# A fused attention and feed-forward block: the output projection of a half batch in two steps of two token tiles instead of four steps of one

## The chip, the core and the metric

The kernel is one launch on one core of a Trainium2 chip. The metric is the device time of the launch in microseconds (us), the median of three runs. The core has a matrix engine (TensorE, "PE" in the profile; its weight loads are "PEld"), a vector engine (VectorE, "DVE"), a scalar engine (ScalarE, "ACT"), GpSimd ("POOL"), and SyncE ("SP"), whose only work here is to issue transfers. Each engine runs its own list of instructions in order. The engines meet at semaphores alone.

## What is computed

The input is x with 8 batches of 1024 tokens and 256 columns. The reference, cut to what matters:

```python
h = layernorm(x)
q, k, v = h @ Wq, h @ Wk, h @ Wv             # 16 query heads of 16 columns, 4 key/value heads
q, k = rope(q), rope(k)
p = softmax(q k^T / sqrt(256))               # 1024 x 1024 for each of the 16 heads
a = (p @ v, heads side by side) @ Wo         # the output projection that the change moves
x = x + layernorm(a)
x = x + layernorm(layernorm(x) @ ternary(W)^T * alpha + bias)
```

## The kernel before

The work is cut into 16 half batches (b, qc) of 512 query tokens, and each half batch into 32 steps (STEPS). A step handles one key/value head of the four (g) and one tile of 128 keys (kt). In each step the four query heads of the group have their scores made against the key tile, exponentiated, and multiplied with the values of an earlier step. At the same time the row maxima of a later group are found from a second, separate product of queries and keys.

In the order of TensorE, one step is a loop over i = 0 to 3:

- `maxima` (L1142): half a unit of scores for the row maxima into the PSUM tile `smax`. The matmuls at i = 0 and 1 fill side 1, those at i = 2 and 3 fill side 0; a side filled is one "unit", and there are two units in a step. A unit may only be written when VectorE has read the unit two before it (`max_read`).
- the scores matmul (L1204) into a slot of `ring`, a ring of three PSUM banks. A slot may only be written when ScalarE has read what stood in it three jobs before (`ring_read`). It uses the other rows of the array, and runs beside the matmul of `maxima`.
- behind i = 1, the `projections` of the step, if it has any: each job of the tables PRO, PRO1 and EPI takes one slot of the ring too.
- `values` (L1164), the product of probabilities and values, for the step two before (LAG). In a step without a projection it comes in two parts of 256 columns (behind i = 1 and i = 3); in a step with a matrix projection it comes in one part of 512 columns behind i = 3. `values_at` decides that.

ScalarE goes through the ring in the same order: `activation(Exp)` (L1023) for a score, a scaled copy for a projection. VectorE takes the two maxima of a step (`reduce_max`, L1518, a reduction of 128x1024 each). Between the two, and behind the second, it does the `bn_stats` of the three layer norms, by the steps in X_MOM, A_MOM, Y_MOM and F_MOM. How many of them go between the two is told by ROOM: one for a kind of projection that makes the step long on TensorE. What is left over comes behind the second maximum.

The epilogue of a half batch (output projection, layer norm, feed-forward layer, layer norm) runs inside the 32 steps of the next half batch, one step later than its table says (`behind` = 1). The fifteen half batches with scores and an epilogue therefore run their output projection, the jobs WO of EPI, in steps 9, 10, 11 and 12, one tile of 128 tokens in each. A job is six matmuls of 256 columns (L1365; the operands are split into two 16-bit parts, and three of the four products are used, over two halves of the contraction), and ScalarE then copies 128x256 into `act` (line L996). The `bn_stats` of the first two tiles (L1497) lies in step 11 between the two maxima (A_BETWEEN), that of the last two in step 12, behind the second maximum. GpSimd then takes over: mean, variance and root (L325, L326, L469), normalisation (L483) and the residual sum (L587), queued at step 13. The `bn_stats` on the sum (L1504) lie in steps 16 and 17.

Other names in the text: at step 10 ScalarE also copies the finished heads out of PSUM (`read_heads`, L1094), which it does in steps 2, 10, 18 and 26; `high_max` (L1035) and `split_max` (L1532) prepare the maxima of a group, in steps 4, 12, 20 and 28; in step 13 TensorE turns them (job MT, L1274), one more slot of the ring. Jobs named Q are query projections of six matmuls of 512 columns; jobs named FF are the feed-forward layer, two tiles in one job, with eight matmuls of 256 columns and one copy of 128x512 (L1083). The last half batch has no scores beside it; its epilogue has a table of its own (EPI_ALONE).

Of the kernel before, what the change touches and what calls it, by code (L numbers as in the profile page):

```python
# [37 lines left out]
P = 128  # L38
B, S, D = 8, 1024, 256
# [6 lines left out]
ST = HALF // P  # L46
# [40 lines left out]
PRO1_ALONE = {21: [("V", 0), ("V", 1)], 22: [("V", 2), ("V", 3)],   # L87
              25: [("Q", 1, 0)], 26: [("Q", 1, 1)]}

EPI = {8: [("WO", 0, 1)], 9: [("WO", 1, 1)], 10: [("WO", 2, 1)], 11: [("WO", 3, 1)],  # L90
       20: [("HT", 0)], 22: [("HT", 1)], 25: [("FF", 0, 2)], 27: [("FF", 2, 2)]}
EPI_ALONE = {8: [("WO", 0, 1)], 9: [("WO", 1, 1)], 10: [("WO", 2, 1)], 11: [("WO", 3, 1)],
             20: [("HT", 0), ("HT", 1)],
# [1 line left out]


X_MOM_FIRST, X_MOM_SECOND, X_MOM = (1, 3, 5, 7), (21, 21, 24, 24), (16, 17, 26, 31)
A_MOM, Y_MOM, F_MOM = (10, 11), (15, 16), (27, 30)
A_BETWEEN = {10: 1}


INVERT, SPREAD, SCALED = {22: 0, 4: -1}, {22: 0, 4: -1}, {25: 0, 7: -1}
# [10 lines left out]
XT_TILES = 2  # L113
KEY_ROWS, QUERY_ROWS = 24, 29
NORM_OUT, ROOT_OUT, SCALE_OUT, PART_OUT = 3 - LEAD, 6 - LEAD, -3, -2
ROOM = {"Q": 1, "K": 1, "VT": 2, "WO": 1, "FF": 1, "HT": 1}
TWO = 2
XT_JOBS = ((0, 0), (1, 0), (0, 1), (1, 1))
X_SPLIT_FIRST, X_SPLIT = {15: (0, 1, 2, 3)}, {3: (0,), 4: (1,), 5: (2,), 6: (3,)}
# [115 lines left out]
def sandwich_kernel(nc, x, wq, wk, wv, wo, wf, alpha, bias, rope_q, rope_k, out):  # L235
    ctx = ExitStack()
    with ctx:
# [39 lines left out]
        act = sb("act", [P, ST, D], F32)  # L277
# [31 lines left out]
        out_unscale = sb("out_unscale", [P, 1], F32)  # L309
# [56 lines left out]
        ring_full = sem("ring_full")  # L366
        ring_read = sem("ring_read")
# [245 lines left out]
        def scale_heads(eng, h, pair):  # L613

            eng.wait_ge(inv_spread, (h.pair0 + pair + 1) * 16)

            if pair < 0:
                eng.wait_ge(ring_full, h.base)
            elif h.epi is not None:
                eng.wait_ge(ring_full, h.done("WO", ST - 1, 1))  # L620
            eng.tensor_tensor(attnT[:, pair % DT, :], pairs[:, pair % DT, :], inv_rows[:, pair % DT, :], ALU.mult)\  # L621
               .then_inc(divided, 1)
            nth = h.pair0 + pair + 1
            hi, lo = (attn_parts[:, m, pair % DT, :] for m in range(2))
            eng.wait_ge(divided, nth)
            eng.tensor_copy(hi, attnT[:, pair % DT, :]).then_inc(attn_high, 1)
            eng.wait_ge(attn_high, nth)
            eng.tensor_tensor(lo, attnT[:, pair % DT, :], hi, ALU.subtract).then_inc(attn_parted, 1)  # L628
# [338 lines left out]
        def _(eng):  # L967
# [27 lines left out]
            def move(dst, src, unit=1.0):  # L995
                eng.activation(dst, src, ACT.Copy, scale=unit).then_inc(ring_read, 1)  # L996
# [40 lines left out]
            def copy_jobs(h, jobs, n):  # L1037
                for job in jobs:
                    kind, a = job[0], job[1:]
                    src = ring[:, (h.base + n) % RING, :]  # L1040
                    eng.wait_ge(ring_full, h.done(*job))
                    if kind == "MT":
                        par = (a[0] + 1) % 2

                        at_least(eng, max_loaded, (h.group0 + a[0]) * 32)
                        move(max_rows[:, par, :], src[0:MROWS * G * ST, 0:P // 2].bitcast(F16))
                    elif kind == "XT":
                        at_least(eng, x_parted, (h.pro - 1) * len(XT_JOBS))
                        move(xT[:, a[0], a[1] * HALF:(a[1] + 1) * HALF], src, X_UNIT)
                    elif kind == "K":  # L1050

                        if h.pro > 0:
                            eng.wait_ge(rot_step, rot_at(h.pro - 1, "K") + 2)
                        at, to = columns(a)
                        move(rot_in[:, 0, 0, at:to], src[:, 0:to - at], 1.0 / (X_UNIT * W_UNIT))
                    elif kind == "Q":

                        row = h.pro1 if a[0] else h.pro
                        at_least(eng, rot_step, rot_at(row, "Q0") + 4 if a[0] else row * ROT_ALL - 2)
                        at, to = columns(a[2:])  # L1060
                        move(rot_in[:, 1, a[1], at:to], src[:, 0:to - at], 1.0 / (X_UNIT * W_UNIT))
                    elif kind == "VT":
                        move(vT[:, :], src, 1.0 / X_UNIT)
                    elif kind == "VN":
                        at_least(eng, v_ready, h.pro1 * HKV)
                        move(v_next[:, :, :].rearrange("p (c t) n -> p t c n", c=2),
                             src.rearrange("p (t c n) -> p t c n", t=ST, c=2))
                    elif kind == "V":
                        at_least(eng, v_ready, h.pro1 * HKV)
                        move(v_next[:, 2 * a[0]:2 * a[0] + 2, :].rearrange("p t n -> p (t n)"),  # L1070
                             src[:, 0:2 * HKV * HD], 1.0 / X_UNIT)
                    elif kind == "WT":
                        move(wfT[:, :, :].rearrange("p t n -> p (t n)"), src)
                    elif kind == "HT":
                        eng.activation(actT[:, a[0], :], src, ACT.Copy, scale=ACT_UNIT).then_inc(ring_read, 1)  # L1075
                    elif kind == "WO":

                        eng.wait_ge(f_norm, RAISED + (h.epi[0] * 2 + h.epi[1]) * (ST + 2))
                        eng.wait_ge(out_scaled, 3)
                        move(act[:, a[0], :], src[:, 0:D], out_unscale[:, 0:1])  # L1080
                    elif kind == "FF":

                        eng.activation(act[:, a[0]:a[0] + a[1], :].rearrange("p t n -> p (t n)"), src[:, 0:a[1] * D],  # L1083
                                       ACT.Copy, scale=alpha_unit[:, 0:1])\
                           .then_inc(ring_read, 1)
                    n += 1
                return n
# [11 lines left out]
        def _(eng):  # L1099
# [11 lines left out]
            for dt in range(DT):  # L1111
                mm = eng.matmul(smax[:, 1, 1, 0:HKV * HD], ones[:, :], wf_neg[:, dt, 0:HKV * HD],
                                start=(dt == 0), stop=(dt == DT - 1))
# [151 lines left out]
            def projections(h, jobs, n):  # L1265
                for job in jobs:
# [86 lines left out]
                    elif kind == "WO":  # L1353
# [4 lines left out]
                        else:  # L1358
# [2 lines left out]
                        products = [(attnT[:, dt, :], wo_sb[:, dt, :]) for dt in range(DT)] if h.alone else \  # L1361
                                   [(attn_parts[:, am, dt, :], wo_parts[:, wm, dt, :])
                                    for am, wm in PRODUCTS for dt in range(DT)]
                        for k, (at_part, w) in enumerate(products):
                            mm = eng.matmul(dst[:, 0:D], at_part[:, a[0] * P:(a[0] + 1) * P], w,  # L1365
                                            start=(k == 0), stop=(k == len(products) - 1))
                    elif kind == "FF":
                        eng.wait_ge(act_split, (h.epi[0] * 2 + h.epi[1] + 1) * SPLIT_ACT)
                        for t in range(a[1]):
# [12 lines left out]
        def _(eng):  # L1382
# [96 lines left out]
            def statistics(h, s, first, last):  # L1479
# [13 lines left out]
                for t in due(s - h.behind, A_MOM, between_units if last == KT else 0, last if last == KT else between_units):  # L1493
                    if t == 0:
                        eng.wait_ge(a_norm, RAISED + nth * (ST + 1))
                    eng.wait_ge(ring_read, h.done("WO", t * TWO + 1, 1))
                    eng.bn_stats(st_a[0][:, t, :, :].rearrange("p t m -> p (t m)"), pair_of(act, t)).then_inc(a_mom, 1)  # L1497
                    if h.alone and t == ST // TWO - 1:
                        join_here(st_a, ST, a_mom, nth)
# [141 lines left out]
```

## Time and profile before

| | |
|---|---|
| median of three runs | 1436.92 us (1435.73 to 1437.59) |
| the profiled execution: its own time | 1440.07 us |
| the profiled execution: its span | 1437.1 us |
| TensorE busy | 1404.4 us (98%) |
| VectorE busy | 1314.8 us (91%) |
| ScalarE busy | 1242.7 us (86%) |
| GpSimd busy | 770.0 us (54%) |

The span runs from the first to the last instruction of the program. The profiled execution lies 3.15 us above the median. Busy time is an average over stages with different limits. In the fences below, a row of a stretch begins with the stretch itself (from:to, in us from the start of the span) and its length.

### The profile page before, as it was taken

Reading aid. Unit: us, or ns where it says so; the run is one execution under the profiler, and the core shown is the slowest. Engines: PE = TensorE matmul, PEld = TensorE weight load, DVE = VectorE, ACT = ScalarE, POOL = GpSimd, SP = SyncE. Lnnn points to the kernel's source line nnn. Section 1 sums busy time; section 2 is a strip of 40 time slices with the busy share of each in tenths; the row PEclk is TensorE's granted clock in tenths of the full one; section 3 lists DMA queues with packets and bytes.
Section 4 is the critical chain, followed back from the end, with each engine's and each line's share of the span. In section 5 each row is a group of like instructions: output and inputs, shape, how many; then the busy total and the mean of one; then the engine's idle time right before and its main releaser. Section 6 shows DMA issues by size and latency. Waiting matters only on the chain.

```text
span 1437.1 us, 32998 instructions
## 1 busy us (share of the span) xinstructions
PE 1404.4 (98%) x12924; PEld 432.8 (30%) x12924; DVE 1314.8 (91%) x1344; ACT 1242.7 (86%) x2474; POOL 770.0 (54%) x972
## 2 busy tenths in 40 slices
PE   8899999999999999999999999999999999999996
PEld 6122223222232223322232222322233222222235
DVE  6999999999999999999999999999999999999914
ACT  3289999899999999998998989999999999999981
POOL 4533355656476474755556564664747545364250
PEclk9599999999999999999999999999999999999999
DMA  4221121302222030321204022220302213120101
GB/s 148 72 57 35 38 68 38 104 29 72 48 82 72 21 94 28 96 56 46 75 21 121 24 70 55 77 69 24 98 25 69 57 40 80 35 70 18 43 23 38
DMA packets 72095, 83.90 MB, mean 58 GB/s; under 512 B 17316, under 2 KB 58148, under 8 KB 70500
## 3 DMA queue, kind: packets, MB, share of 16 engines
q1 hardware_dynamic: 71940, 81.79, 20.3%
q8 instruction: 102, 1.67, 0.5%
q14 instruction: 53, 0.43, 0.1%
HBM read 46.01 MB, written 24.63 MB: 49 GB/s over the span
## 4 chain that ended last, share of the span: by engine, by line
PE 85%; DVE 8%; ACT 4%; issue 2%; DMA 1%; SPq 0%; POOL 0%; POOLq 0%; DVEq 0%; ACTq 0%
PE pv L1164 35%; PE smax L1142 33%; DVE row_max L1518 6%; PE ring L1365 3%; PE ring L1204 3%; PE ring L1321 3%; ACT probs L1023 2%; PE ring L1373 2%; PE ring L1351 1%; PE ring L1280 1%; PE ring L1303 1%; PE ring L1332 1%; ACT heads L1094 1%; ACT rot_in L996 1%; PE ring L1312 1%
## 5 line engine op out<-in xcount | busy, mean ns | idle before, releaser
L1518 DVE TENSOR_REDUCE row_max<-smax 128x1 f32<-128x1024 f32 x1024 | 1193.3, 1214 | 63.7 <-PE smax L1142 58.1
L1023 ACT ACTIVATE probs<-ring 128x512 f32<-128x512 f32 x2048 | 1103.6, 598 | 92.5 <-PE ring L1204 66.1
L1204 PE MATMUL ring<-q_rows,k_rows 50*128 50x512 f16 x2048 | 641.1, 384 | 0.6 <-DMA q_rows<-max_rows 0.5
L1142 PE MATMUL smax<-k_rows,q_rows 48*128 48x512 f16 x2048 | 628.1, 387 | 8.3 <-DVE row_max L1518 6.5
L1164 PE MATMUL pv<-probs,v_cols 128*32 128x256 f32 (+1 forms) x7128 | 627.2, 424 | 4.0 <-ACT heads L1094 4.0
L1142 PEld LDWEIGHTS smax<-k_rows,q_rows 48*128 48x128 f16 x2048 | 114.2, 94 | 473.0 <-issue 243.2
L1164 PEld LDWEIGHTS pv<-probs,v_cols 128*32 128x32 f32 x7128 | 140.7, 108 | 333.6 <-issue 191.0
L1204 PEld LDWEIGHTS ring<-q_rows,k_rows 50*128 50x128 f16 x2048 | 130.6, 93 | 52.3 <-ACT probs L1023 48.8
L621 POOL TENSOR_TENSOR attnT<-pairs,inv_rows 128x512 f32<-128x512 f32 x31 | 39.5, 1273 | 176.9 <-DMA inv_rows<-inv_sums_dram 176.9
L600 POOL TENSOR_TENSOR act<-act,bias_sb 128x256 f32<-128x256 f32 x60 | 42.6, 731 | 53.3 <-ACT act L1083 53.2
L325 POOL TENSOR_SCALAR sf_nm<-sf_bn 128x4 f32<-128x4 f32 x15 | 3.5, 231 | 96.3 <-DVE sf_bn L1511 96.3
L1365 PE MATMUL ring<-wo_parts,attn_parts 128*128 128x256 f16 x360 | 49.6, 274 | 2.1 <-issue 1.0
L592 POOL CAST act_parts<-actT 128x512 f16<-128x512 f32 x30 | 18.3, 611 | 58.5 <-ACT actT L1075 58.5
L325 POOL TENSOR_SCALAR sy_nm<-sy_bn 128x4 f32<-128x4 f32 x15 | 3.5, 233 | 79.6 <-DVE sy_bn L1504 79.6
L1094 ACT ACTIVATE heads<-pv 128x512 f32<-128x512 f32 x64 | 38.5, 601 | 6.1 <-PE pv L1164 5.3
L996 ACT ACTIVATE rot_in<-ring 128x512 f32<-128x512 f32 (+1 forms) x43 | 24.4, 567 | 22.1 <-PE ring L1321 12.6
L587 POOL TENSOR_TENSOR res<-res,act 128x256 f32<-128x256 f32 x60 | 41.9, 735 | 0.0
L1511 DVE BATCH_NORM_STATS2 sf_bn<-act 128x6 f32<-128x512 f32 x32 | 22.2, 695 | 21.2 <-POOL act L600 21.1
L1321 PE MATMUL ring<-x_parts,wq_parts 128*128 128x512 f16 x168 | 41.1, 381 | 0.0
L1365 PEld LDWEIGHTS ring<-wo_parts,attn_parts 128*128 128x128 f16 x360 | 30.4, 97 | 30.7 <-issue 19.1
L628 POOL TENSOR_TENSOR attn_parts<-attnT,attn_parts 128x512 f16<-128x512 f32 x31 | 36.0, 1160 | 2.5
L996 ACT ACTIVATE act<-ring,out_unscale 128x256 f32<-128x256 f32 x64 | 30.7, 480 | 6.7 <-PE ring L1365 6.7
(182 smaller groups left out, 1122.7 us busy)
## 6 DMA issues: line engine op xcount, KB each, us to landing
q_stage_dram<-q_parts SPq DMA_DIRECT2D x48, 256.0 KB, 2.5
q_rows<-q_stage_dram SPq DMA_DIRECT2D x30, 384.0 KB, 5.5
res<-in_L_attn_x SPq DMA_DIRECT2D x16, 512.0 KB, 4.1
pairs<-heads SPq DMA_DIRECT2D x63, 128.0 KB
inv_rows<-inv_sums_dram SPq DMA_DIRECT2D x31, 256.0 KB
out<-res SPq DMA_DIRECT2D x15, 512.0 KB, 3.8
x_in<-in_L_attn_x SPq DMA_DIRECT2D x7, 1024.0 KB, 6.9
k_rows<-k_stage_dram SPq DMA_DIRECT2D x62, 96.0 KB, 3.1
```

The lines of the kernel that those rows point to most:

```text
L587: eng.tensor_tensor(res[:, t, :], res[:, t, :], act[:, t, :], ALU.add).then_inc(y_added, 1)
L600: eng.tensor_tensor(act[:, t, :], act[:, t, :], bias_sb[:, :], ALU.add).then_inc(biased, 1)
L621: eng.tensor_tensor(attnT[:, pair % DT, :], pairs[:, pair % DT, :], inv_rows[:, pair % DT, :], ALU.mult)\
L996: eng.activation(dst, src, ACT.Copy, scale=unit).then_inc(ring_read, 1)
L1023: eng.activation(probs[:, s % PSLOTS, j, :], ring[:, (h.base + n) % RING, :], ACT.Exp, scale=score_unit).then_inc(ring_read, 1)
L1094: eng.activation(heads[:, g % 2, :], pv[:, :], ACT.Copy).then_inc(heads_read, 1)
L1142: mm = eng.matmul(smax[:, side, c, :], q_rows[at:to, qc, kv * KVP + jp, qt * P:(qt + 1) * P], k_rows[at:to, kv, c * 512:(c + 1) * 512], st ...
L1164: mm = eng.matmul(pv[j * VCOLS:(j + 1) * VCOLS, cols], v_cols[:, g, kt, :], probs[:, s % PSLOTS, j, cols], start=(kt == 0 and first == 0), ...
L1204: eng.matmul(ring[:, (h.base + n) % RING, :], k_rows[at:to, g, kt * P:(kt + 1) * P], q_rows[at:to, h.qc, g * KVP + j // 2, :], start=True, ...
L1321: mm = eng.matmul(dst[:, :], wq_parts[:, wm, dt, a[1], :], x_parts[:, xm, dt, at:at + HALF], start=(k + dt == 0), stop=(k == len(PRODUCTS) ...
L1365: mm = eng.matmul(dst[:, 0:D], at_part[:, a[0] * P:(a[0] + 1) * P], w, start=(k == 0), stop=(k == len(products) - 1))
L1518: eng.tensor_reduce(row_max[:, g % 2, at:at + 1], smax[:, side, :, :].rearrange("p c n -> p (c n)"), AX.X, ALU.max).then_inc(max_read, 1)
```

## The change

The jobs WO of the table EPI are now two instead of four, with two tiles each: at table steps 8 and 10, which are steps 9 and 11 of the half batch that runs. Each makes twelve matmuls into one slot of the ring, 256 columns beside 256, and ScalarE copies both tiles with one instruction of 128x512. Steps 10 and 12 have no projection any more. ROOM has no place between the two maxima for WO, and A_BETWEEN is empty. A_MOM goes from (10, 11) to (9, 11): the `bn_stats` of the first two tiles comes in step 10 and that of the last two in step 12, both behind the second maximum. The waits name the new jobs. The last epilogue keeps its four jobs; its first `bn_stats` stands one step earlier.

```diff
-EPI = {8: [("WO", 0, 1)], 9: [("WO", 1, 1)], 10: [("WO", 2, 1)], 11: [("WO", 3, 1)],
+EPI = {8: [("WO", 0, 2)], 10: [("WO", 2, 2)],
        20: [("HT", 0)], 22: [("HT", 1)], 25: [("FF", 0, 2)], 27: [("FF", 2, 2)]}
...
-A_MOM, Y_MOM, F_MOM = (10, 11), (15, 16), (27, 30)
-A_BETWEEN = {10: 1}
+A_MOM, Y_MOM, F_MOM = (9, 11), (15, 16), (27, 30)
+A_BETWEEN = {}
...
-ROOM = {"Q": 1, "K": 1, "VT": 2, "WO": 1, "FF": 1, "HT": 1}
+ROOM = {"Q": 1, "K": 1, "VT": 2, "WO": 0, "FF": 1, "HT": 1}
...
-                eng.wait_ge(ring_full, h.done("WO", ST - 1, 1))
+                eng.wait_ge(ring_full, h.done("WO", ST - TWO, TWO))
...
-                        move(act[:, a[0], :], src[:, 0:D], out_unscale[:, 0:1])
+                        move(act[:, a[0]:a[0] + a[1], :].rearrange("p t n -> p (t n)"), src[:, 0:a[1] * D], out_unscale[:, 0:1])
...
-                        for k, (at_part, w) in enumerate(products):
-                            mm = eng.matmul(dst[:, 0:D], at_part[:, a[0] * P:(a[0] + 1) * P], w,
-                                            start=(k == 0), stop=(k == len(products) - 1))
+                        for t in range(a[1]):
+                            at = (a[0] + t) * P
+                            for k, (at_part, w) in enumerate(products):
+                                mm = eng.matmul(dst[:, t * D:(t + 1) * D], at_part[:, at:at + P], w,
+                                                start=(k == 0), stop=(k == len(products) - 1))
...
-                    eng.wait_ge(ring_read, h.done("WO", t * TWO + 1, 1))
+                    eng.wait_ge(ring_read, h.done("WO", t * TWO, TWO) if not h.alone else h.done("WO", t * TWO + 1, 1))
```

## Rows read from the trace of the kernel before

**Rows 1.** The page's chain that ended last: shares of the span by engine.

```profile
PE 85%; DVE 8%; ACT 4%; issue 2%; DMA 1%; SPq 0%; POOL 0%; POOLq 0%; DVEq 0%; ACTq 0%
```

**Rows 2.** Busy time by stretch (length, PE, PEld, DVE, ACT, POOL, clock), steps 9 to 15.

```profile
506.80:509.75 2.95, 2.95 (x26) 0.98 (x22) 2.90 (x3) 2.84 (x6) 2.95 (x4) 1.00 0.02 6
509.75:512.83 3.08, 3.08 (x26) 0.98 (x23) 2.58 (x3) 2.92 (x6) 3.00 (x3) 1.00 0.15 45
512.83:515.78 2.95, 2.95 (x26) 0.98 (x22) 2.40 (x4) 2.42 (x5) 2.85 (x3) 1.00 0.54 178
515.78:518.74 2.96, 2.96 (x27) 0.98 (x24) 2.90 (x3) 2.46 (x6) 2.13 (x1) 1.00 0.00 0
518.74:520.99 2.25, 2.25 (x30) 0.66 (x27) 2.25 (x5) 1.82 (x5) 1.08 (x3) 1.00 0.00 0
520.99:523.41 2.42, 2.42 (x29) 0.63 (x25) 2.42 (x3) 2.25 (x6) 2.31 (x5) 1.00 0.04 8
523.41:525.62 2.21, 2.21 (x28) 0.56 (x24) 2.21 (x3) 2.12 (x5) 2.21 (x4) 1.00 0.82 268
```

**Rows 3.** The same view: steps 9 to 12 together, sum over the fifteen half batches.

```profile
sum 180.71, PE 178.57 PEld 58.44 DVE 162.90 ACT 160.16 POOL 155.95; mean PE 11.90 PEld 3.90 DVE 10.86 ACT 10.68 POOL 10.40
```

**Rows 4.** The chain in order of time (start, length), ends of step 8 and step 9.

```profile
506.30 0.57 PE pv L1164 x8
...
507.41 0.76 PE ring L1365 x6
...
508.70 0.12 PE ring L1204
508.83 1.00 PE pv L1164 x8
```

**Rows 5.** The same view: the feed-forward job of step 28, eight matmuls.

```profile
556.76 0.98 PE ring L1373 x8
```

**Rows 6.** Busy time by stretch: a step with job Q, and the step behind.

```profile
527.84:531.31 3.47, 3.47 (x26) 0.89 (x23) 3.47 (x5) 2.92 (x6) 0.17 (x1) 1.00 0.98 185
531.31:533.77 2.46, 2.28 (x28) 0.54 (x24) 2.45 (x3) 2.38 (x6) 2.18 (x5) 1.00 0.71 112
```

**Rows 7.** Timeline of PE: the value product behind the heads copy, step 18.

```profile
532.10 0.64 PE L1164 MATMUL pv<-probs,v_cols 128*32 128x256 f32 x8 [0.18 <-ACT heads L1094]
```

**Rows 8.** Groups of instructions by form: the copies out of the ring.

```profile
L996 ACT ACTIVATE act<-ring,out_unscale 128x256 f32<-128x256 f32 x64 | 30.7, 480 | 6.7 <-PE ring L1365 6.7
L996 ACT ACTIVATE rot_in<-ring 128x512 f32<-128x512 f32 x37 | 22.1, 597 | 16.8 <-PE ring L1321 12.6 <-PE ring L1303 3.4 <-PE ring L1312 0.7
L1083 ACT ACTIVATE act<-ring,alpha_unit 128x512 f32<-128x512 f32 x30 | 21.1, 705 | 0.6
```

**Rows 9.** Timeline of DVE in steps 11 to 13.

```profile
513.47 1.23 DVE L1518 TENSOR_REDUCE row_max<-smax 128x1 f32<-128x1024 f32 x1 [0.56 <-PE smax L1142]
...
518.87 0.17 DVE L1532 SCALAR_TENSOR_TENSOR max_parts<-row_max,max_parts 128x16 f16<-128x16 f32 x1
518.95 0.70 DVE L1497 BATCH_NORM_STATS2 sa_bn<-act 128x6 f32<-128x512 f32 x1
```

**Rows 10.** The chain: steps 16 to 18 where all three are without projection.

```profile
1280.22 1.21 DVE row_max L1518
1281.44 0.61 DVE sy_bn L1504
1282.05 2.25 DVE row_max L1518 x2
...
1286.05 0.05 issue
```

**Rows 11.** Busy time by stretch: steps 17 and 18 of that half batch.

```profile
1280.58:1283.23 2.65, 2.28 (x28) 0.56 (x25) 2.65 (x4) 2.57 (x6) 0.00 (x0) 1.00 0.86 195
1283.23:1286.09 2.86, 2.31 (x24) 0.54 (x25) 2.86 (x4) 2.62 (x5) 0.92 (x3) 1.00 0.45 97
```

**Rows 12.** Timeline of POOL: the residual sum, four tiles, in step 15.

```profile
523.63 2.80 POOL L587 TENSOR_TENSOR res<-res,act 128x256 f32<-128x256 f32 x4
```

## The prediction, made before the changed kernel was run

> **What bounds the kernel now.** I read three views in turn. First the page's chain of work that ended last: 85% of it is TensorE, so a step is worth what it takes there [rows 1]. Then the busy time by stretch, with one stretch for each step, cut where the first matmuls of a step start. The reader should compare the first number of a row (the length) with the PE and DVE figures. The steps with a piece of the output projection (9 to 12) take 2.95, 3.08, 2.95 and 2.96 us with TensorE busy throughout; the plain step 15 takes 2.21 [rows 2]. Over fifteen half batches the four steps take 180.71 us, 12.05 each; 11.94 is the undisturbed one, and what is over it, 1.6 us in all, is one wait ahead of the first output matmul in six of the fifteen [rows 2, 3]. Last the chain in order of time, which splits a step: 0.54 us for a pair of score matmuls with its partner (506.87 to 507.41), 0.57 for a half value product, 1.00 for a whole one, 0.76 for six output matmuls, and 0.12 of waiting for a slot of the ring [rows 4]. A plain step is therefore 2 x (0.54 + 0.57) = 2.22, and an output step 0.54 + 0.76 + 0.54 + 0.12 + 1.00 = 2.96. VectorE is as full in plain steps: back to back, two row maxima take 2.25, 1.13 each [rows 10], so 2.26 a step against TensorE's 2.21. It can be late by a little, and no more: it starts 0.64 after the first matmul of its unit when it was idle (513.47 against 512.83 [rows 2, 9]), needs 1.21 to its end, and TensorE wants the side back 2.21 after that matmul, with 0.05 for the handover [rows 10]. That is 2.21 - 1.21 - 0.05 - 0.64 = 0.31 us of room.
>
> **The double jobs (steps 9 and 11).** No matmul is saved: twelve in one step for six in each of two. The nearest row for length is the feed-forward job, eight matmuls of the same form in 0.98 [rows 5]; against 0.76 for six that is 0.11 each, so twelve take 0.98 + 4 x 0.11 = 1.42. The step: 0.54 + 1.42 + 0.54 + 1.00 = 3.50; I take 3.49. The wait of 0.12 for the ring goes, as the longer job gives ScalarE time to read the scores ahead of it. A step with a query projection has nearly the same shape and takes 3.47 [rows 6]. Against the 2.95 of steps 9 and 11 that is +0.54 each, +1.08. In the six half batches that wait ahead of the output matmuls the 0.12 is hidden in that wait already; the wait stays and the 0.12 is no gain there: +0.7 us over the kernel.
>
> **The steps that become plain.** Step 12 goes from 2.96 to 2.21, -0.75. The whole value product becomes two halves, 1.14 for 1.00, which is in that figure. Step 10 also has the heads copy on ScalarE, which waits for the last value product of step 9; before, the output matmuls stood between it and the next value product. Now they do not. Behind a query step the same thing is seen: the value product stands 0.79 after the start of the step for 0.54 (532.10 against 531.31), and the step takes 2.46 [rows 6, 7]. The copy of two tiles is 0.705 against 0.597 for a query copy [rows 8], so ScalarE comes to the heads some 0.04 later: 2.50. Bounds: 2.46, and 2.86, the longest step 18, where VectorE is late too [rows 11]. I take 2.50, the row with the same steps ahead of it: 3.08 to 2.50, -0.58. Together: +1.08 - 0.58 - 0.75 = -0.25 us per half batch. If that were all, it would be 15 x 0.25 - 0.7 = 3 us faster.
>
> **ScalarE.** Two copies of 0.480 become one of 0.705 [rows 8]: 0.255 less, twice per half batch, 7.6 us in all. I cost this at nothing: it is off the path, for TensorE has no gap in these stretches except the 0.12 that I have counted [rows 2, 4]. The Trainium skill says in "Perfetto Trace Analysis", section "Optimizing Scalar/DVE Operations", that grouping into larger operations can improve throughput if the engine is saturated. The copies do get shorter here; the sum by that rule is the rival below.
>
> **VectorE: the two `bn_stats`.** One costs 0.61 from its start to the next [rows 10]. The first moves from step 11, between two maxima, to the end of step 10. Behind it comes a step of 3.49 in which VectorE has 2.26 to do; the second unit of step 11 is filled 1.95 after the first for 1.11, so the 0.61 is caught up there: nothing. If that cover were gone it would cost what the next one does. The second stays at the end of step 12, but step 12 is plain now. Before, TensorE took 2.96 over it, and its first maximum of step 13 came at 518.95 + 0.61 = 519.56, only 0.18 later than an idle start would be (518.74 + 0.64). Now: first maximum at 0.64 after the start of step 12, second at 1.77, `split_max` at 2.91, `bn_stats` 0.08 behind it [rows 9] at 3.00, first maximum of step 13 at 3.61, ended at 4.82, handed over at 4.88. TensorE is at the start of step 14 at 2.21 + 2.25 = 4.46. It waits 0.42, and step 13 takes 2.67 instead of 2.25. The same event is in the trace where steps 16 to 18 are all plain: a `bn_stats` at the end of 16 and of 17 makes the next steps 2.65 and 2.86 for 2.21 [rows 10, 11], so 0.44 for the first and 0.65 at most for a second on top. I take 0.42 as the distance is the same, and 0.65 as the upper end; the lower end is 0, if the lateness were absorbed.
>
> **What follows step 13.** Step 14 took 2.42 since the turned maxima took a slot and TensorE waited 0.21 for the ring (2.42 for 2.21 [rows 2]); after a pause of 0.42 ScalarE has caught up and that wait is gone. But VectorE stays at its limit now: steps 14, 15 and 16 go at 2.26. So 14: -0.16, 15: +0.05, 16: +0.05 where it is plain (a query step has room and takes up the rest). Steps 13 to 16: +0.42 - 0.16 + 0.05 + 0.05 = +0.36, or +0.31 where step 16 is a query step. The two last half batches have no query projection in 17 either; their step 17 comes with VectorE later by what it had in hand, so about 2.81 for 2.65, +0.16.
>
> **GpSimd, SyncE and the last epilogue.** GpSimd waits for the second `bn_stats`; it ends some 0.3 us later, counted from step 9. The residual sums of the first two tiles are half done with the row at 523.63, so at 525.03, and those of the last two at 526.43 [rows 12]. The `bn_stats` that wants the former stands behind at least one maximum of step 16, which begins at 525.62 and goes on until 526.83 at the earliest. Covered. `scale_heads` and the transfers name the same point of work, and no transfer is added or moved past another. The clock column reads 1.00 in every stretch, the level of 2.4 GHz, and TensorE stays as busy. The last epilogue keeps its jobs, and nothing else is queued on VectorE there: nothing.
>
> **Sum.** Seven half batches with step 16 plain: -0.25 + 0.36 = +0.11. Six with a query step at 16: +0.06. The two last: +0.11 + 0.16 = +0.27. So 0.8 + 0.4 + 0.5 = 1.7, and 0.7 for the ring wait that is no gain in six of them: +2.4; with roundings I say +2.2 us. The profiled execution would be 1440.07 + 2.2 = 1442.3, and its span 1439.3. That execution stands 3.15 above the median; the predicted median is 1436.92 + 2.2 = 1439.1.
>
> **Rivals.**
> - *VectorE swallows the second `bn_stats`.* Steps 13 to 16 stay as they were, the gain of 0.25 stays, less 0.7: 1434. For it: before, the same `bn_stats` at the same place cost 0.04. Against: that was behind 2.96 us of TensorE work. Chance 0.10.
> - *Slower: the first `bn_stats` isn't swallowed either.* Place: end of step 10. If the second unit of step 11 were filled less than 0.61 later than in a plain step, or if the late heads copy made ScalarE late in step 11, TensorE would wait another 0.44 in each half batch [rows 11]: 15 x 0.44 = 6.6, 1445.7. Against: it is filled 0.85 later by the count above. Chance 0.15.
> - *ScalarE is the bound.* Then the 0.51 per half batch counts in full: 1436.9 - 7.6 = 1429. For it: it is busy 2.84 and 2.92 of steps 9 and 10. Against: 2.42 and 2.46 in steps 11 and 12, which are no shorter [rows 2]. The page named under ScalarE would give this. Chance 0.05.
> - *It does not do what it says:* a double job is drawn apart by a wait between its tiles, and the steps sum to what they were: 1437. Nothing in the diff waits inside a job. Chance 0.06.
>
> **How the numbers follow.** My forecast has 0.64; its own range is 1436.5 to 1442, from 0 to 0.2 us more per half batch at steps 10 and 13, and as much less. About 0.2% (2.9 us) is what a measurement of this kernel can tell from no change: below 1434.0 or above 1439.8. The forecast lies near the upper edge, so I split its 0.64 into 0.44 same and 0.20 slower. Faster: 0.09 of the first rival and 0.05 of the third, 0.14. Same: 0.44, 0.06 of the last and 0.01 of the first, 0.51. Slower: 0.20 and 0.15, 0.35. The range that should hold 8 in 10 leaves out ScalarE as the bound and the far end of the slower rival: 1433.5 to 1443.5.
>
> **What would show it.** Steps 9 and 11 at 3.49, 10 at 2.50, 12 at 2.21, with no ring wait in 9 and 11; step 13 at 2.67 with TensorE released by VectorE's row maximum at the start of step 14; 14 and 15 at 2.26. ScalarE's busy time down by about 7 us without use. It would be wrong if step 14 still began 2.25 behind 13, or if a wait for VectorE stood in step 11.

## The result and the profile after

| | before | changed |
|---|---|---|
| median, first comparison (6 and 6 runs) | 1437.07 us | 1443.03 us |
| median, repeated beside the experiments | 1437.14 us (23 runs) | 1442.14 us (6 runs) |
| ratio, with its 95% interval | | 1.0040 (1.0026 to 1.0054); repeated 1.0038 (1.0025 to 1.0051) |
| profiled execution, own time (span) | 1440.07 us (1437.1) | 1440.51 us (1438.7) |
| TensorE / VectorE / ScalarE busy | 1404.4 / 1314.8 / 1242.7 us | 1395.5 / 1312.1 / 1241.3 us |

The changed kernel is slower, by 5 us in both comparisons. (Runs at a clearly lower TensorE clock are left out of every ratio: one of these six, 1816.43 us at a mean granted clock of 0.651 where the others had 0.983 to 0.987, without which the median is 1442.13 us, and one of four further down.)

The two profiled executions lie closer together than the medians, since the start differed between them: the first half batch with an epilogue began at 147.25 us before and at 144.99 after. From there to the end of the span it is 1289.86 us before and 1293.73 after, 3.9 us more (in a second trace of each kernel 1290.73 and 1293.89, 3.2 us more). So I compare steps, not spans.

The page's chain that ended last, of the changed kernel: TensorE's share fell by 7 points, VectorE's rose by 4 and ScalarE's by 2 [rows 1].

```profile
PE 78%; DVE 12%; ACT 6%; issue 2%; DMA 1%; SPq 0%; POOL 0%; POOLq 0%; DVEq 0%; ACTq 0%
```

Busy time by stretch of the changed kernel, steps 9 to 16 of one half batch (from:to length, then PE, PEld, DVE, ACT, POOL), to be held against [rows 2]:

```profile
840.67:844.15 3.48, 3.48 (x33) 1.47 (x30) 3.01 (x3) 2.92 (x6) 3.48 (x4) 1.00 0.03 9
844.15:846.62 2.47, 2.29 (x30) 0.55 (x26) 2.03 (x3) 2.39 (x6) 2.39 (x3) 1.00 0.02 3
846.62:850.10 3.48, 3.48 (x33) 1.47 (x30) 3.38 (x4) 2.92 (x6) 3.33 (x4) 1.00 0.66 188
850.10:852.32 2.22, 2.22 (x30) 0.57 (x26) 1.84 (x3) 1.96 (x6) 1.78 (x1) 1.00 0.00 0
852.32:855.04 2.72, 2.31 (x29) 0.65 (x26) 2.72 (x5) 2.67 (x6) 0.92 (x3) 1.00 0.00 0
855.04:857.31 2.27, 2.27 (x26) 0.55 (x26) 2.27 (x3) 1.80 (x5) 2.16 (x4) 1.00 0.04 11
857.31:859.67 2.36, 2.36 (x30) 0.64 (x27) 2.36 (x3) 2.25 (x5) 2.36 (x5) 1.00 0.83 273
859.67:861.87 2.20, 2.20 (x26) 0.55 (x25) 2.20 (x3) 2.01 (x5) 0.96 (x2) 1.00 0.36 102
sum 21.20, PE 20.61 PEld 6.46 DVE 19.82 ACT 18.92 POOL 17.39; mean PE 2.58 PEld 0.81 DVE 2.48 ACT 2.37 POOL 2.17
```

The reader should see two things. Steps 9 to 12 take 11.65 us, 0.29 less than the 11.94 before. Steps 13 to 15 take 7.35 us for 6.88, and in step 13 (852.32) TensorE works 2.31 of 2.72 us while VectorE works all of it. With step 16 the eight steps are 21.20 for 21.03: 0.17 us lost in each of fifteen half batches.

The chain in order of time of the same half batch, steps 12 to 14:

```profile
850.76 0.04 issue
850.81 2.36 DVE row_max L1520 x2
853.16 0.08 DVE max_parts L1534
853.24 0.62 DVE sa_bn L1499
853.86 1.14 DVE row_max L1520
855.00 0.04 issue
855.04 0.39 PE smax L1142
...
859.61 0.34 PE smax L1142
859.95 0.09 PE ring L1204
860.04 0.13 PE smax L1142
860.17 0.09 PE ring L1204
```

From 850.81 to 855.00 the chain is VectorE's: two maxima, `split_max`, the `bn_stats` of the layer norm, one more maximum, and only then may TensorE fill the side. That is the wait of step 13. The last four rows are the start of step 16, where the first two score matmuls each came 0.09 us behind their partners; before they came together. The stretch of step 15 above ends at the first of these late matmuls. Cut at its partner, 0.10 us earlier, steps 15 and 16 are:

```profile
857.31:859.57 2.26, 2.26 (x29) 0.54 (x25) 2.26 (x3) 2.15 (x5) 2.26 (x5) 1.00 0.82 269
859.57:861.87 2.30, 2.30 (x30) 0.65 (x26) 2.30 (x3) 2.11 (x5) 1.06 (x2) 1.00 0.39 113
```

### The profile page after: what moved, and what is told of

Read it like the earlier page. It is cut to its first block, busy times and chain, and to the rows that moved or that the text cites. A ratio compares the mean times of both kernels' runs of the same rounds, so it can differ in the third digit from the quotient of the medians.

```text
span 1438.7 us, 33388 instructions
## 1 busy us (share of the span) xinstructions
PE 1395.5 (97%) x13164; PEld 433.5 (30%) x13164; DVE 1312.1 (91%) x1344; ACT 1241.3 (86%) x2444; POOL 770.1 (54%) x972
## 4 chain that ended last, share of the span: by engine, by line
PE 78%; DVE 12%; ACT 6%; issue 2%; DMA 1%; SPq 0%; POOL 0%; POOLq 0%; DVEq 0%; ACTq 0%
PE pv L1164 32%; PE smax L1142 30%; DVE row_max L1520 9%; PE ring L1367 3%; ACT probs L1023 3%; PE ring L1321 3%; PE ring L1204 3%; PE ring L1375 2%; ACT heads L1094 1%; PE ring L1351 1%; PE ring L1280 1%; PE ring L1332 1%; PE ring L1303 1%; DVE sa_bn L1499 1%; ACT act L996 1%
## 5 line engine op out<-in xcount | busy, mean ns | idle before, releaser
L1204 PE MATMUL ring<-q_rows,k_rows 50*128 50x512 f16 x2048 | 630.4, 383 | 1.0 <-DMA q_rows<-max_rows 0.8
L1164 PEld LDWEIGHTS pv<-probs,v_cols 128*32 128x32 f32 x7368 | 145.3, 108 | 363.0 <-issue 217.1
L1204 PEld LDWEIGHTS ring<-q_rows,k_rows 50*128 50x128 f16 x2048 | 125.7, 93 | 34.1 <-ACT probs L1023 30.1
L1367 PE MATMUL ring<-wo_parts,attn_parts 128*128 128x256 f16 x360 | 44.4, 273 | 1.5 <-issue 1.2
L996 ACT ACTIVATE act<-ring,out_unscale 128x512 f32<-128x512 f32 (+1 forms) x34 | 22.6, 663 | 21.5 <-PE ring L1367 21.5
```

Source lines behind the costliest of these rows:

```text
L1164: mm = eng.matmul(pv[j * VCOLS:(j + 1) * VCOLS, cols], v_cols[:, g, kt, :], probs[:, s % PSLOTS, j, cols], start=(kt == 0 and first == 0), ...
L1204: eng.matmul(ring[:, (h.base + n) % RING, :], k_rows[at:to, g, kt * P:(kt + 1) * P], q_rows[at:to, h.qc, g * KVP + j // 2, :], start=True, ...
L1367: mm = eng.matmul(dst[:, t * D:(t + 1) * D], at_part[:, at:at + P], w, start=(k == 0), stop=(k == len(products) - 1))
```

## The experiments

Two theories stood against each other. A: VectorE comes late out of the plain step 12, as its second `bn_stats` no longer has a long TensorE step over it. B: the longer double jobs themselves, or ScalarE's longer copy, are what costs, and the wait for VectorE is only where it shows. Two more were open: whether ScalarE was a bound at all, and why the medians differ by 5 to 6 us where the steps give 3: over the fifteen half batches steps 9 to 12 sum to 176.66 us for 180.71, steps 13 to 15 to 110.23 for 103.29, and steps 16 and 17 give 0.3 more, together +3.2.

### The second `bn_stats` put into step 11 (A against B)

```diff
-A_MOM, Y_MOM, F_MOM = (9, 11), (15, 16), (27, 30)
-A_BETWEEN = {}
+A_MOM, Y_MOM, F_MOM = (9, 10), (15, 16), (27, 30)
+A_BETWEEN = {10: 1}
...
-ROOM = {"Q": 1, "K": 1, "VT": 2, "WO": 0, "FF": 1, "HT": 1}
+ROOM = {"Q": 1, "K": 1, "VT": 2, "WO": 1, "FF": 1, "HT": 1}
...
+                    if not h.alone:
+                        eng.wait_ge(ring_read, h.done('WO', 2, TWO))
                     norm_attention(eng, nth)
...
-                    eng.wait_ge(ring_read, h.done("WO", t * TWO, TWO) if not h.alone else h.done("WO", t * TWO + 1, 1))
-                    eng.bn_stats(st_a[0][:, t, :, :].rearrange("p t m -> p (t m)"), pair_of(act, t)).then_inc(a_mom, 1)
+                    eng.wait_ge(ring_read, h.done("WO", 0, TWO) if not h.alone else h.done("WO", t * TWO + 1, 1))
+                    eng.bn_stats(st_a[0][:, t, :, :].rearrange("p t m -> p (t m)"), pair_of(act, t if h.alone else 0)).then_inc(a_mom, 1)
```

This kernel leaves out the statistics of the last two token tiles and takes those of the first two twice.

> The changed kernel with the second bn_stats taken out of the plain step 12 and put between the two maxima of step 11, where TensorE has a double job. To be free to stand there it reads the first two token tiles again, so the statistics of the last two tiles are not computed; GpSimd waits for the second output job by itself. Theory A (VectorE late out of step 12 is the loss): step 13 back from 2.73 to 2.25, step 14 to 2.42, steps 15 and 16 to 2.21; steps 9 to 12 stay at 3.49, 2.46, 3.49, 2.21; together 0.28 us per half batch less than the kernel before, 0.46 less than the changed one: some 1434 us, 7 below the changed kernel. Theory B (the longer double jobs on TensorE, or ScalarE's longer copy, are the loss, and the wait for VectorE is only where it shows): the same time as the changed kernel within 1 us, about 1442.

Measured: 1435.38 us, against 1437.14 for the kernel before beside it; ratio 0.9986 (0.9977 to 0.9995), so 6.8 us below the changed kernel's 1442.14. Busy time by stretch, steps 9 to 15:

```profile
584.53:588.02 3.49, 3.49 (x34) 1.48 (x30) 2.88 (x3) 2.93 (x6) 3.49 (x4) 1.00 0.55 191
588.02:590.48 2.46, 2.28 (x29) 0.54 (x26) 2.02 (x3) 2.38 (x6) 2.38 (x3) 1.00 0.02 3
590.48:593.97 3.49, 3.49 (x34) 1.48 (x30) 3.49 (x5) 2.93 (x6) 3.35 (x4) 1.00 0.57 188
593.97:596.18 2.21, 2.21 (x29) 0.56 (x26) 2.21 (x3) 1.95 (x6) 2.13 (x3) 1.00 0.00 0
596.18:598.43 2.25, 2.25 (x30) 0.66 (x27) 2.25 (x4) 2.20 (x5) 1.99 (x4) 1.00 0.00 0
598.43:600.86 2.43, 2.43 (x31) 0.64 (x26) 2.43 (x3) 2.27 (x6) 2.43 (x5) 1.00 0.03 8
600.86:603.07 2.21, 2.21 (x30) 0.56 (x26) 2.21 (x3) 2.12 (x5) 1.58 (x3) 1.00 0.54 174
```

Every one of these steps is as theory A said: 2.25, 2.43 and 2.21 behind the same four steps of 3.49, 2.46, 3.49 and 2.21. Theory B falls: jobs and copies are the same, and the kernel is faster than the one before. By its steps the gain over the kernel before should have been larger than the 1.8 us measured; the section on the rest of the difference shows one place in its trace where it lost time.

### The second `bn_stats` twice in step 12, the first twice in step 10 (the price, and the cover)

```diff
+        spare_bn = sb("spare_bn", [P, TWO * 3], F32)
...
+                    if not h.alone and t == 1:
+                        eng.bn_stats(spare_bn[:, :], pair_of(act, t))
                     eng.bn_stats(st_a[0][:, t, :, :].rearrange("p t m -> p (t m)"), pair_of(act, t)).then_inc(a_mom, 1)
```

> The changed kernel with the second bn_stats done twice at the end of the plain step 12 (the first time into an unused tile), to price one of them there. VectorE on the path: step 13 goes from 2.73 to 3.35 (by 0.61), steps 14 to 16 as they were, 15 x 0.61 = 9 us above the changed kernel. If VectorE had cover there, the first 0.3 us of it would be free and the sum below 5 us.

The other kernel has `t == 0` in the place of `t == 1`.

> The changed kernel with the first bn_stats done twice at the end of step 10 (the first time into an unused tile). Behind it comes a double job, 3.49 us on TensorE for 2.26 on VectorE. Theory: that cover takes the second one too; steps 11 to 13 stay at 3.49, 2.21, 2.73 and the time is that of the changed kernel within 1 us. If the cover were only as large as one bn_stats, step 12 would grow by up to 0.6 us, 9 us in all, as it does behind step 12.

Measured, one execution each: 1449.26 us with the doubled one in step 12, 1441.91 with it in step 10. Busy time by stretch, steps 12 and 13 of the first:

```profile
854.74:856.95 2.21, 2.21 (x28) 0.56 (x26) 1.83 (x3) 1.95 (x6) 1.75 (x1) 1.00 0.00 0
856.95:860.29 3.34, 2.32 (x31) 0.67 (x27) 3.34 (x6) 2.71 (x6) 0.93 (x3) 1.00 0.00 0
```

and steps 10 to 13 of the second:

```profile
592.37:594.83 2.46, 2.28 (x29) 0.54 (x26) 2.02 (x3) 2.38 (x6) 2.38 (x3) 1.00 0.05 10
594.83:598.32 3.49, 3.49 (x34) 1.48 (x30) 3.49 (x5) 2.93 (x6) 3.35 (x4) 1.00 0.58 188
598.32:600.53 2.21, 2.21 (x29) 0.56 (x26) 2.21 (x3) 1.95 (x6) 1.65 (x1) 1.00 0.00 0
600.53:603.26 2.73, 2.32 (x31) 0.66 (x27) 2.73 (x5) 2.68 (x6) 0.93 (x3) 1.00 0.00 0
```

The same instruction costs its whole 0.61 us behind step 12 (3.34 for 2.73; 15 x 0.61 = 9.2) and nothing behind step 10, where the next step is a double job. The execution of 1449.26 us is 7.1 above the changed kernel's median, but 8.8 and 9.0 above its two traced executions (1440.51 and 1440.22). What a piece of VectorE work costs here is set by the TensorE step behind it.

### One copy split into two (is ScalarE a bound?)

```diff
-                        move(act[:, a[0]:a[0] + a[1], :].rearrange("p t n -> p (t n)"), src[:, 0:a[1] * D], out_unscale[:, 0:1])
+                        for t in range(a[1]):
+                            if t < a[1] - 1:
+                                eng.activation(act[:, a[0] + t, :], src[:, t * D:(t + 1) * D], ACT.Copy, scale=out_unscale[:, 0:1])
+                            else:
+                                move(act[:, a[0] + t, :], src[:, t * D:(t + 1) * D], out_unscale[:, 0:1])
```

> The changed kernel with ScalarE's one copy of 128x512 split again into two of 128x256, nothing else. ScalarE off the path (my view): the two copies end 0.15 us later than the one; the heads copy in step 10 comes later by that, step 10 is 2.46 to 2.65, the rest is unchanged: 0 to 3 us above the changed kernel. ScalarE as the bound (rival): two times 0.25 us per half batch are lost, 7.6 us above the changed kernel.

Measured: 1444.25 us, ratio to the kernel before 1.0050 (1.0037 to 1.0063), 2.1 above the changed kernel. Busy time by stretch, steps 9 to 11:

```profile
589.59:593.08 3.49, 3.49 (x34) 1.48 (x30) 2.78 (x3) 2.92 (x7) 3.49 (x4) 1.00 0.50 179
593.08:595.68 2.60, 2.29 (x30) 0.54 (x26) 2.02 (x3) 2.52 (x6) 2.52 (x3) 1.00 0.05 9
595.68:599.16 3.48, 3.48 (x32) 1.47 (x29) 3.38 (x4) 2.92 (x7) 3.34 (x4) 1.00 0.55 188
```

Of these three only step 10 grew, by 0.14 (2.60 for 2.46), and 15 x 0.14 = 2.1. That the medians differ by the same 2.1 is in part chance: this trace lost about as much again outside these steps, as the section on the rest of the difference shows. ScalarE is no bound in steps 9 and 11. In step 10 it is on the path for one thing, the heads copy, which TensorE awaits.

### The second double job one step later (a version that beats both)

```diff
-EPI = {8: [("WO", 0, 2)], 10: [("WO", 2, 2)],
+EPI = {8: [("WO", 0, 2)], 11: [("WO", 2, 2)],
...
-A_MOM, Y_MOM, F_MOM = (9, 11), (15, 16), (27, 30)
-A_BETWEEN = {}
+A_MOM, Y_MOM, F_MOM = (11, 11), (15, 16), (27, 30)
+A_BETWEEN = {11: 1}
...
-ROOM = {"Q": 1, "K": 1, "VT": 2, "WO": 0, "FF": 1, "HT": 1}
+ROOM = {"Q": 1, "K": 1, "VT": 2, "WO": 1, "FF": 1, "HT": 1}
...
+                a_when = A_MOM if not h.alone else (9, 11)
-                for t in due(s - h.behind, A_MOM, between_units if last == KT else 0, last if last == KT else between_units):
+                for t in due(s - h.behind, a_when, between_units if last == KT else 0, last if last == KT else between_units):
```

> Correct version: the second double job one step later, in steps 9 and 12 instead of 9 and 11, with the first bn_stats between the two maxima of step 12 and the second behind them. Theory A: step 12 is 3.49 us long and covers both; step 9 3.49, 10 2.46, 11 2.21, 12 3.49, 13 2.25, 14 2.42, 15 and 16 2.21: 0.28 us per half batch below the kernel before, about 1434 us, faster by 0.2 to 0.3%. Theory B: no better than the changed kernel, about 1442, as the jobs and copies are the same.

Measured: 1434.43 us, ratio to the kernel before 0.9983 (0.9975 to 0.9992). Busy time by stretch, steps 11 to 15:

```profile
1180.12:1182.34 2.22, 2.22 (x30) 0.57 (x26) 2.22 (x3) 2.13 (x5) 2.16 (x3) 1.00 0.61 137
1182.34:1185.82 3.48, 3.48 (x32) 1.47 (x29) 3.44 (x4) 2.92 (x7) 3.02 (x2) 1.00 0.30 105
1185.82:1188.07 2.25, 2.25 (x29) 0.66 (x27) 2.25 (x5) 2.09 (x5) 0.96 (x3) 1.00 0.00 0
1188.07:1190.50 2.43, 2.43 (x31) 0.64 (x26) 2.43 (x3) 2.27 (x6) 2.32 (x5) 1.00 0.01 2
1190.50:1192.71 2.21, 2.21 (x29) 0.56 (x26) 2.21 (x3) 2.12 (x5) 2.21 (x4) 1.00 0.82 270
```

Both `bn_stats` now lie in the long step 12, the gain of 0.29 in steps 9 to 12 is kept, and this version is 2.7 us faster than the kernel before and 7.7 faster than the changed one, with the whole computation in it.

### The rest of the difference: where the code loads fall

> The changed kernel once more, beside the others on the same chip, for a second trace. The step lengths of the first trace (3.49, 2.46, 3.49, 2.21, 2.73, 2.26, 2.36) should repeat to 0.01 us; they account for 3 us over the kernel before. If the difference of the medians is again near 6 us, the rest should stand in stretches outside steps 9 to 17: the wait ahead of the output matmuls and steps 7 and 8.

Measured: 1442.14 us, six runs from 1440.11 to 1444.99. The step lengths repeated (3.49, 2.46, 3.49, 2.21, 2.73, 2.26, 2.36). What did not fit were stretches such as step 7 of the last but one half batch. Cut at the score matmuls, it took 3.42 and 3.92 us in the two traces of the changed kernel, for 2.21 and 2.73 in the two traces of the kernel before. SyncE's queue there, in order: it stores the inverse sums, waits until they have landed, issues their broadcast, and only then the maxima rows that TensorE needs for step 8. The timeline of SyncE before:

```profile
1251.53 0.34 SPq L776 DMA_DIRECT2D inv_sums_dram<-inv_sums  x1
1253.05 0.64 SPq L783 DMA_DIRECT2D inv_rows<-inv_sums_dram  x1
1253.74 1.36 SPq L824 DMA_DIRECT2D q_rows<-max_rows  x2
```

and of the changed kernel:

```profile
1250.94 0.34 SPq L776 DMA_DIRECT2D inv_sums_dram<-inv_sums  x1
1253.81 0.65 SPq L783 DMA_DIRECT2D inv_rows<-inv_sums_dram  x1
1254.50 1.36 SPq L824 DMA_DIRECT2D q_rows<-max_rows  x2
```

The store took 1.52 us from issue to the next issue before, 2.87 after. The DMA view of that stretch of the changed kernel (queue, kind: packets, MB, share; then the issues with their time to landing) shows what else was there; in the same stretch before there is no packet of kind instruction:

```profile
q8 instruction: 1, 0.02, 2.0%
...
inv_sums_dram<-inv_sums SPq DMA_DIRECT2D x1, 16.0 KB, 2.8
```

TensorE then waited, in the timeline of PE of the changed kernel:

```profile
1257.81 0.39 PE L1204 MATMUL ring<-q_rows,k_rows 50*128 50x512 f16 x1 [0.82 <-DMA q_rows<-max_rows]
```

A load of 16 KB of code met the store. The five other kernels with double jobs and no added increments show the same place, with 3.56 to 4.13 us. The changed kernel has 33388 instructions for 32998, so its loads come at other places. The Trainium skill says in "Runtime: NRT & Kernel Launch", section "Instruction fetch mechanics", that code is refilled in blocks of 16 KiB over a queue of the sequencer's own. The trace agrees: queue q8 moved 1.67 MB in 102 packets before, 16 KB each.

> The kernel before once more, for a second trace of it. The steps 9 to 16 should repeat to 0.01 us. The place of the code loads (packets of kind instruction) should repeat too, and with it the time from the store of the inverse sums to the issue of their broadcast: 1.5 us where no load of 16 KB is near, 1.8 to 2.1 in the same six or seven half batches as in the first trace. If that time scatters from run to run instead, the loads are not its cause.

Measured, one execution: 1439.04 us. The steps repeated, and so did the places: of 31 stores, those followed by more than 1.7 us were the same seven as in the first trace, with a load of 16 KB of code that began within 0.7 us of the issue in all but the first. The first took 1.93 us in both traces with no load beside it, so a code load is not the only thing that lengthens a store. The loads are tied to the program, not to the run.

Two ways to move them were tried. The first puts 128 more sequencer instructions on TensorE in one place, ahead of its first projection:

```diff
             warm(WARM_BEHIND)
             eng.wait_ge(consts, CONSTS)
+            for _ in range(128):
+                eng.sem_inc(shifted, 1)
```

> The kernel before with 128 more instructions of TensorE's sequencer (increments of an unused semaphore) ahead of its first projection, nothing else; they move every later place at which TensorE's code is loaded. Theory of the code loads: the seven half batches in which a load meets the store of the inverse sums are other ones, step 7 and the wait in step 9 change by tenths of a microsecond up to 2 us in some, and the median moves by up to 2 us with steps 10 to 16 as before. Rival: where the loads fall does not matter, steps 7 and 9 are as in the kernel before and the median is within 0.5 us plus what the 128 instructions cost at the start (1 to 5 us).

> The changed kernel with the same 128 instructions. Theory of the code loads: part of the distance between the changed kernel's 5 us and the 3 us that its steps 9 to 17 account for is where its loads happen to fall; with the loads moved, the extra 1.2 to 1.7 us in step 7 of the last but one half batch goes, and the median comes 1 to 2 us nearer to the shifted kernel before. Rival: the extra time belongs to the change itself (the later steps), then step 7 there keeps it.

Measured: 1457.45 us (ratio 1.0148) and 1458.08 (1.0146). This was a poor tool: the start alone grew by some 16 us, far over the 1 to 5 expected, and the medians scatter too much for a difference of 2 us. What it did show, in the traces: the long stores moved to other half batches, and the changed kernel's step 7 of the last but one half batch was back at its plain length. The second way puts two such instructions behind each matmul of the lead steps, where TensorE waits for VectorE anyway:

```diff
                             maxima(h, mg, mkt, 1 - i // 2, i % 2)
+                            for _ in range(2 if h.lead else 0):
+                                eng.sem_inc(shifted, 1)
```

> The kernel before with 96 increments of an unused semaphore on TensorE's sequencer, two behind each matmul of the twelve lead steps, where TensorE waits for VectorE in every unit; so the later code loads move and the start should cost little (0 to 3 us; the 128 in one place cost 16). Theory of the code loads: the half batches with a store of inverses longer than 1.5 us are other ones, steps 10 to 31 stay, and what changes behind the start stands in steps 7 to 9 alone, 0 to 2 us either way.

> The changed kernel with the same 96 increments. Its distance to the kernel before with them has no part left that comes from where the loads fell in one of the two alone. Steps 9 to 17 account for 3 us; if that and the hidden ring wait are all, the distance is 3 to 4 us; if it stays at 5 to 6 us, the rest is not the place of the loads and stays open.

> The version with the second double job in steps 9 and 12, with the same 96 increments: 3 to 4 us below the kernel before with them by its steps (0.28 us per half batch, less the ring wait that is no gain where step 9 waits anyway), and 6 to 7 us below the changed kernel with them.

Measured:

| kernel | median with the 96 | ratio to the plain kernel before, with them | ratio without them |
|---|---|---|---|
| before | 1437.36 us (11 runs) | 1.0006 (0.9997 to 1.0016) | 1 |
| changed | 1440.36 us (11 runs) | 1.0022 (1.0013 to 1.0031) | 1.0038 (1.0025 to 1.0051) |
| second job later | 1434.20 us (12 runs) | 0.9982 (0.9973 to 0.9992) | 0.9983 (0.9975 to 0.9992) |

The plain kernel before had 1437.04 us beside these. With the instructions the changed kernel is 3.0 us above the kernel before, near what the steps give, and the later job is 3.2 below it and 6.2 below the changed one. By the medians, then, 96 instructions that compute nothing take 2 of the 5 us away. But the two intervals of the changed kernel overlap between 1.0025 and 1.0031, and the traces do not bear it out. From the start of the first half batch with an epilogue to the end of the span they show, one execution each:

| | before | changed | distance | of it outside steps 9 to 17 |
|---|---|---|---|---|
| first traces | 1289.86 us | 1293.73 us | 3.9 us | 0.7 us |
| second traces | 1290.73 us | 1293.89 us | 3.2 us | 1.1 us |
| with the 128 | 1289.60 us | 1291.59 us | 2.0 us | -1.3 us |
| with the 96 | 1287.16 us | 1294.85 us | 7.7 us | 4.5 us |

A second trace of the same kernel differs from the first by 0.9 and 0.2 us, and one with increments by up to 2.7 us, most of it in steps 7 to 9. So what lies outside steps 9 to 17 looks like no property of the schedule. But the 96 did not bring the two traced kernels closer: the changed one still had long waits at step 7, in other half batches, and the kernel before had lost most of its own. These two executions took 1442.45 and 1433.74 us, near the slow end and at the fast end of their eleven. That the medians with the 96 differ by just what the steps give may be chance, and how much of the 5 us the place of the code loads makes is not shown.

Two more things differ between runs of one kernel. The start scatters: in the twelve traces without the 128, the first half batch with an epilogue begins between 144.3 and 147.3 us. And a long wait can be followed by a slower clock. In the trace with two copies, TensorE waited 1.53 us at that place in the last but one half batch, and right behind it the granted clock was 0.50, the 1.2 GHz level, for 3.4 us (timeline of PE, and busy time by stretch):

```profile
1261.21 0.39 PE L1208 MATMUL ring<-q_rows,k_rows 50*128 50x512 f16 x1 [1.53 <-DMA q_rows<-max_rows]
```

```profile
1261.70:1265.10 3.40, 3.40 (x23) 0.67 (x24) 2.42 (x2) 2.17 (x4) 3.25 (x5) 0.50 0.02 5
```

Step 8 took 3.54 us there for 2.21. The trace with the second `bn_stats` in step 11 has the same at the same place, behind a wait of 1.37 us. The changed kernel waited 0.82 and 1.32 us there and kept its clock in both traces; with the 96 it waited 1.45 us at another place and kept it too. Whether its slower runs lost time in this way is open.

## Why the prediction came out as it did

The median of the first comparison, 1443.0 (1442.1 without the run left out above), lies in the range (1433.5 to 1443.5), near its upper end. The sign of the forecast (+2.2, called most likely within 0.2%) was right, its size was not: +5.1, and +5.0 in the repeat. By its own steps:

- **The double jobs:** forecast 3.49, measured 3.48 in this half batch and 3.49 in others; the ring wait is gone. Right.
- **The plain steps:** step 10 forecast 2.50, measured 2.47; step 12 2.21, measured 2.22. The gain of steps 9 to 12 was forecast as 0.25 and was 0.29. Over all fifteen, waits included, they took 176.66 us for the 180.71 of [rows 3]. In the changed kernel:

```profile
sum 176.66, PE 172.50 PEld 60.98 DVE 152.10 ACT 152.75 POOL 155.94; mean PE 11.50 PEld 4.07 DVE 10.14 ACT 10.18 POOL 10.40
```

- **ScalarE at nothing:** right in its sum, and right that it was no bound; the rival of 1429 us is out. That rival made 7.6 us of the merged copy. Splitting it again cost 0.14 us in step 10 by way of the heads copy, 2.1 in all, and nothing in steps 9 and 11. The 0.04 us that the text had put on that link for the longer copy did not show (2.46 and 2.47 for 2.50). The Trainium skill says in "Perfetto Trace Analysis", section "Optimizing Scalar/DVE Operations", that larger operations can improve throughput if the engine is saturated. Here ScalarE was busy 2.92 of the 3.48 us of step 9, and splitting the copy left that step as long as it was.
- **The first `bn_stats` covered:** right, and with room for a second one. The rival of 1445.7 us is out.
- **The second `bn_stats`:** the mechanism and the place were right, the size a little small: step 13 at 2.67 forecast, 2.72 measured. VectorE began its first maximum of step 12 at 850.81, 0.71 behind the start of the step, where I had put 0.64 from another step. The rival that VectorE swallows it is out.
- **What follows:** step 14 forecast 2.26, measured 2.27. Steps 15 and 16 were forecast at 2.26 each; cut at their first matmuls they took 2.26 and 2.30, VectorE's pace and some of the 0.09 us by which the score matmuls of step 16 come late. In six half batches step 16 has a query projection, and the text held that such a step has room and takes up the rest. It did not: these steps take 3.56 us for 3.47 before, so step 16 costs 0.09 us in all fifteen. Step 17 of the two last half batches: 2.81 forecast, 2.83 measured.
- **The sum:** +0.11 per half batch was forecast, +0.06 with a query projection at 16, and +0.17 measured in both, so 0.8 us more in the two traces first compared (+3.2 for the +2.4 of the sum): a mis-sized term, made of the small ones above.
- **The step that failed** is the sentence that nothing else moves ("no transfer is added or moved past another", costed at nothing). In the traces 0.7 and 1.1 us lie outside steps 9 to 17. One place is step 7 of the last but one half batch, 1.2 us longer than before in both pairs, behind a store that a code load had met; with the 128 increments it was back at 2.21. The rest of the medians' 5 us stands in no trace and stays open. I had looked at which transfers the kernel issues, and not at the ones that load its code, though 390 instructions were added.

The chance of slower by over 0.2% was set at 0.35, against 0.51 for no difference that can be told, with the forecast 0.7 us short of that edge. It came out slower. That the range held is in part luck: for its own mechanism the text had given 1436.5 to 1442, and the upper end of the range was drawn for the rival of the first `bn_stats`, which did not come about.

## What to carry to other kernels

Where two engines both take about a step's length, a piece of work on the second has no price of its own: it costs nothing ahead of a long step of the first and its full length ahead of a short one, so when jobs are merged, everything that leaned on the steps they left must be placed anew. Here moving the second double job by one step, with both `bn_stats` at that step, turned 5 us of loss into 2.7 of gain. And a difference of 0.1% between two kernels with different instruction counts should be compared stretch by stretch, in more than one trace of each and with some idle instructions put in, before it is given a cause in the schedule: here they moved a traced kernel by up to 2.7 us.

## What was not expected of the hardware

- A code load of 16 KB beside a small store to DRAM went with a longer store: 1.5 us from the store's issue to the next one in most cases with none near, mostly 1.8 to 3.4 where one fell close.
- An increment of a semaphore as an instruction of its own on TensorE's sequencer is not cheap: in the trace with 128 in a row they started 0.15 us apart, and the first half batch with an epilogue began some 16 us later (162.7 for 146.5 us). Ninety-six in steps with slack cost 0.3 us in all by the medians, within their scatter.
- In step 16 of the changed kernel the first score matmul starts 0.1 us behind its partner in all fifteen half batches, where TensorE was just released by VectorE; before, it starts with it. More waits stand ahead of that matmul than in the steps beside it, and I take them for the cause, but no run has tested it.
- The granted clock fell to the 1.2 GHz level for 3.4 us in the middle of two of the fourteen traces, after TensorE had waited 1.37 and 1.53 us. In a third trace a wait of 1.45 us was not followed by one.
